# The last expert layer of a four-layer kernel, with its tokens sorted by expert

## The chip, the cores and the metric

The kernel runs on the eight cores of one Trainium2 chip, the same program on each. A core has a matrix engine (TensorE, here PE, its weight loads PEld), a vector engine (VectorE, DVE), an engine for functions of one operand (ScalarE, ACT), a general one (GpSimd, POOL) and one that issues DMAs (SyncE, SP). The metric is the time on the device of the slowest core, in microseconds, and less is better. Times are medians of several runs.

## The reference

Four layers follow each other. Each normalises x, computes a mixer s and a gate g from it, and adds s * g to x. The change touches the gate of the last one: a mixture of 8 experts of width 512, of which each token takes 2, and a shared expert of width 256.

```python
def _L3_ffn_ref(x, gate_w, gate_k, up_k, down_k, sh_gate, sh_up, sh_down):
    E, K, D, F, FS = 8, 2, 128, 512, 256
    xt = x.reshape(-1, d)
    scores = jax.nn.softmax(xt @ gate_w.T, axis=-1)
    topk_w, topk_i = jax.lax.top_k(scores, K)
    combine = (jax.nn.one_hot(topk_i, E) * topk_w[..., None]).sum(axis=1)
    g = jnp.einsum('nd,edf->enf', xt, gate_k)
    u = jnp.einsum('nd,edf->enf', xt, up_k)
    eo = jnp.einsum('enf,efd->end', jax.nn.silu(g) * u, down_k)
    y = jnp.einsum('end,ne->nd', eo, combine)
    shared = jax.nn.silu(xt @ sh_gate) * (xt @ sh_up) @ sh_down
    return y + shared
...
g = _silu(_L3_ffn_ref(xn, ...)); x = x + s * g
```

The mixer s of this layer is causal attention with 16 heads of 8 over 1024 tokens of a batch. There are four batches.

## The kernel before

Two cores share a batch. In the last layer each core owns 512 of the 1024 tokens as queries (TQ = 512), in the columns of tiles with the 128 features in the partitions. P is 128 and CH is 512, one bank of PSUM in fp32.

The last layer has three stages. `project_rotary` makes queries and keys, splits each into three bf16 parts, stores them to a scratch in DRAM and, in between, computes the router (`Router`): logits, softmax, the two largest of 8, and a weight for each token and expert. `attend` does attention and all experts together. `finish_attention` divides, multiplies by the output weights and writes the result. Between stages all engines meet at a border.

The experts (`Experts`, from line 1757) are cut into 34 blocks of width 128: two shared ones and four for each of the 8 experts. Every block is computed for all 512 tokens: a gate and an up matmul of 512 columns in fp32 (`tensor_gate`, L1859), tanh on ACT (L1885), two operations on DVE (L1899 and L1909) that make silu(gate) * up, on POOL a product with the token's weight for this expert, spread over all partitions (`gpsimd_weigh`, L1928), and a down matmul (`tensor_down`, L1875) that adds all blocks up in one bank. The weights of a token that did not choose the expert are zero. The weights of the blocks, 6.7 MB, are loaded by SP from `e3_w`.

Attention works on 16 heads, four at a time, in four passes. For each head PE first computes its scores in six tiles (L2587), only so that DVE finds each row's maximum (L2689 with the causal mask `hide`, L2694 without). POOL splits the maximum into three bf16 parts (L2545 to L2550), PE turns them (L2578), DVE copies them (L2683), and POOL moves them by DMA into rows of the query operand (L2558). In the pass itself PE computes scores anew for eight groups of keys (L2604, and L2607 adds the mask), ACT takes the exponential (L2649), and PE multiplies by the values (L2621).

`attention_order` writes the order of all this down by hand: every engine follows one list of events. A "find" is one tile of a maximum, or a "turn". A lead of finds for four heads and a bit comes first, and then the finds of the next four heads run between the scores of a pass. "slot" entries say where expert blocks may stand; the blocks are spread evenly over the weights of the slots. LEAD_ROTARY = (4, 2, 3) gives the lead's slots twice the weight of one in a pass. A block's down comes two blocks later. Gate and up results and the tiles of the finds share a ring of three PSUM banks (`Ring`), taken and given back in the order of the list.

## Time and profile before

| | us |
|---|---|
| median of three runs | 1115.95 |
| lowest and highest | 1113.73 and 1117.01 |
| the profiled execution | 1111.81 |
| its span, slowest core | 1110.0 |
| the other cores' spans | 1104.8 to 1109.2 |
| PE busy | 985.6 (89%) |
| DVE busy | 690.8 (62%) |
| ACT busy | 516.2 (47%) |
| POOL busy | 265.9 (24%) |

The span runs from the first to the last instruction of a core. Busy time of PE is modelled, because its matmuls are pipelined: the means of single matmuls overlap, and rates are better read from how far apart their starts lie. An fp32 matmul appears as two records. The shares are means over all four layers; the last one begins at about 887 us.

### The profile page before, as it was taken

To read this page: it belongs to the slowest core of one execution; us is meant where nothing else is said; L and a number is where in the kernel's file an instruction comes from. 1 tells how busy PE (TensorE), PEld (TensorE's weight loads), DVE (VectorE), ACT (ScalarE), POOL (GpSimd) and SP (SyncE) were. 2 spreads that over 40 slices of the span, in tenths; PEclk is the share of its full clock that TensorE was granted. 3 is DMA by queue.
4 is the path that set the end of the run, shared out by engine and by line. 5 is a ranking of instruction groups with operands and counts; after the bars stand their busy time and mean duration, and the time that the engine had idled before them with its cause. 6 is when DMAs were issued, how large, how long until landed. Compare 5 with 4: busy or idle time off the path is not lost.

```text
span 1110.0 us, 12175 instructions; the slowest of 8 cores (1104.8 to 1110.0 us)
## 1 busy us (share of the span) xinstructions
PE 985.6 (89%) x3814; PEld 404.1 (36%) x3814; DVE 690.8 (62%) x1206; ACT 516.2 (47%) x899; POOL 265.9 (24%) x413
## 2 busy tenths in 40 slices
PE   7878877898999999999977799999998648999994
PEld 4332222454444444444453222222222323344431
DVE  6769999684344434444456687778882456777623
ACT  4456666513335333533354365556567331344551
POOL 0037676310000000000003423232231012444421
PEclk9988999999999999999998689999999778999997
DMA  4309000004987776777244164000000257300000
GB/s 115 79 0 278 8 1 0 3 1 100 270 210 151 152 151 140 146 156 153 50 100 106 32 117 99 6 7 6 6 6 6 74 143 219 141 1 6 7 5 15
DMA packets 28929, 90.61 MB, mean 82 GB/s; under 512 B 9817, under 2 KB 12698, under 8 KB 21586
## 3 DMA queue, kind: packets, MB, share of 16 engines
q1 hardware_dynamic: 26824, 88.87, 33.9%
q10 hardware_dynamic: 504, 0.80, 0.3%
q8 instruction: 30, 0.49, 0.2%
q0 software_dynamic: 1536, 0.16, 0.1%
q14 instruction: 35, 0.29, 0.1%
HBM read 84.26 MB, written 3.82 MB: 79 GB/s over the span
## 4 chain that ended last, share of the span: by engine, by line
PE 63%; DVE 13%; issue 7%; ACT 7%; POOL 4%; DMA 3%; SPq 2%; PEld 1%; POOLq 0%; PEldq 0%; ACTq 0%; DVEq 0%
PE f_pg L1337 13%; PE f_acc L1307 13%; PE a_acc L2621 7%; PE a_ring L1859 6%; PE a_ring L2587 6%; PE a_score L2604 6%; PE a_e_acc L1875 4%; DVE ms_hs L797 3%; ACT ms_decay L741 2%; DVE a_mx L2694 2%; PE l_prod L1071 1%; ACT ms_c_sb L746 1%; ACT a_prob L2649 1%; DMA e_qst<-scratch2q 1%; SPq L2503 1%
## 5 line engine op out<-in xcount | busy, mean ns | idle before, releaser
L2649 ACT ACTIVATE a_prob<-a_score 128x512 f32<-128x512 f32 (+3 forms) x384 | 183.5, 546 | 115.1 <-PE a_score L2604 76.2
L2694 DVE TENSOR_REDUCE a_mx<-a_ring 128x1 f32<-128x512 f32 x288 | 186.4, 684 | 39.4 <-PE a_ring L2587 38.0
L1390 ACT ACTIVATE f_sg<-f_pg 128x512 f32<-128x512 f32 x162 | 95.2, 597 | 155.7 <-PE f_pg L1337 154.3
L1462 DVE TENSOR_TENSOR f_hid<-f_slot,f_sg 128x512 f32<-128x512 f32 x120 | 82.7, 692 | 122.8 <-PE f_acc L1307 110.6
L2587 PE MATMUL a_ring<-e_kst,e_qst 72*128 72x512 bf16 x352 | 133.9, 394 | 17.2 <-DMA e_qst<-scratch3q 5.1
L2604 PE MATMUL a_score<-e_qst,e_kst 75*128 75x512 bf16 (+3 forms) x384 | 133.3, 363 | 6.5 <-ACT a_prob L2649 4.9
L1337 PE MATMUL f_pg<-xn,early 128*128 128x512 f32 x216 | 111.8, 603 | 3.8 <-SPq L81 3.8
L1307 PE MATMUL f_acc<-f_hid,early 128*128 128x512 f32 x216 | 110.3, 592 | 0.0
L2060 POOL MEMSET vst<- 128x2048 f32 x2 | 3.6, 1804 | 378.7 <-PEq L81 341.1
L2621 PE MATMUL a_acc<-a_prob,vst 128*32 128x512 f32 (+3 forms) x768 | 93.8, 561 | 0.1
L2587 PEld LDWEIGHTS a_ring<-e_kst,e_qst 72*128 72x128 bf16 x352 | 34.7, 100 | 127.1 <-DVE a_mx L2694 65.3
L774 POOL TENSOR_TENSOR ms_hc<-ms_hs,ms_c_sb 128x1024 f32<-128x1024 f32 x31 | 73.0, 2358 | 31.7 <-DVE ms_hs L797 30.7
L1859 PE MATMUL a_ring<-xn_own,e_w 128*128 128x512 f32 x136 | 69.1, 632 | 2.2 <-DVE a_mx L2689 1.5
L1899 DVE SCALAR_TENSOR_TENSOR e_sg<-e_th,a_ring 128x512 f32<-128x512 f32 x42 | 28.9, 688 | 67.4 <-ACT e_th L1885 67.4
L1885 ACT ACTIVATE e_th<-a_ring 128x512 f32<-128x512 f32 x42 | 25.1, 597 | 86.1 <-PE a_ring L1859 81.1
L690 PE MATMUL ms_p_y<-ms_hc,ident 128*128 128x512 f32 x124 | 60.3, 609 | 3.0 <-POOL ms_hc L774 2.2
L1337 PEld LDWEIGHTS f_pg<-xn,early 128*128 128x128 f32 x216 | 41.2, 193 | 57.6 <-issue 56.7
L741 ACT ACTIVATE ms_decay<-delta,a_neg 128x512 f32<-128x512 f32 x64 | 43.9, 687 | 39.0 <-DVE ms_hs L797 39.0
L1307 PEld LDWEIGHTS f_acc<-f_hid,early 128*128 128x128 f32 x216 | 41.0, 190 | 51.7 <-issue 50.9
L1928 POOL TENSOR_TENSOR e_hid<-e_prod,wide 128x512 f32<-128x512 f32 x36 | 45.6, 1270 | 51.5 <-DVE e_prod L1909 51.4
L2604 PEld LDWEIGHTS a_score<-e_qst,e_kst 75*128 75x128 bf16 x384 | 37.3, 99 | 54.4 <-ACT a_prob L2649 21.5
L1875 PE MATMUL a_e_acc<-e_hid,e_w 128*128 128x512 f32 x96 | 50.5, 607 | 6.1 <-POOL e_hid L1928 6.1
(380 smaller groups left out, 1436.4 us busy)
## 6 DMA issues: line engine op xcount, KB each, us to landing
f_slot<-table SPq DMA_DIRECT2D x60, 512.0 KB, 7.1
r_slot<-table SPq DMA_DIRECT2D x20, 512.0 KB, 7.4
e_w<-in_e_w SPq DMA_DIRECT2D x10, 768.0 KB, 12.7
early<-in_e_w SPq DMA_DIRECT2D x6, 1152.0 KB, 17.4
wide<-table SPq DMA_DIRECT2D x48, 128.0 KB, 6.2
f_late<-in_e_w SPq DMA_DIRECT2D x3, 1152.0 KB, 22.6
wide<-table SPq DMA_DIRECT2D x8, 256.0 KB, 6.2
e_qst<-scratch2q SPq DMA_DIRECT2D x9, 192.0 KB
```

Of the source, the lines that this page charges most:

```text
L774: pool.tensor_tensor(hc[:, m % BUF, :], hs[:, m % BUF, :], c_sb[:, m % 2, :], ALU.mult).then_inc(hc_ready, 1)
L1307: pe.matmul(acc[:, c, :], weight(r, 1), hid[:, k % BUF, :], start=(r == 0), stop=(r == NB - 1)).then_inc(down_mm, 1)
L1337: pe.matmul(pg[:, k % GATES, :], weight(r, 0), cut(xn, c), start=True, stop=True).then_inc(gate_mm, 1)
L1390: act.activation(sg[:, k % BUF, :], pg[:, k % GATES, :], ACT.Silu).then_inc(sg_ready, 1)
L1462: dve.tensor_tensor(hid[:, k % BUF, :], experts.slot(n)[:, r % QUAD, :], sg[:, k % BUF, :], ALU.mult).then_inc(hid_ready, 1)
L1859: pe.matmul(ring.bank(entry), self.w[:, r, i, :], self.xn[:, c * CH:(c + 1) * CH], start=True, stop=True).then_inc(ring.filled, 1)
L1875: pe.matmul(self.acc[:, :], self.w[:, r, 2, :], src, start=(r == 0), stop=(r == self.NB - 1)).then_inc(self.down_mm, 1)
L2587: mm = pe.matmul(slot[:, 0:k1 - k0], qst[0:ROWS, h, q0:q0 + P], kst[0:ROWS, h, k0:k1], start=True, stop=True)
L2604: mm = pe.matmul(slot[:, 0:CH - lo], kst[:, h, g * P:(g + 1) * P], qst[:, h, qc * CH + lo:(qc + 1) * CH], start=True, stop=True)
L2621: mm = pe.matmul(acc[32 * hh:32 * hh + 32, lo:CH], vst[:, g, h0 + hh, :], prob[:, g % 2, hh, lo:CH], start=(g == 0), stop=(g == KT - 1), s ...
L2649: act.activation(prob[:, g % 2, hh, lows[g]:CH], score[:, n % NSC, 0:CH - lows[g]], ACT.Exp, scale=scale).then_inc(prob_ready, 1)
L2694: dve.tensor_reduce(mx[:, hh, qt, half:half + 1], slot[:, 0:k1 - k0], AX.X, ALU.max).then_inc(ring.emptied, 1)
```

## The change

The last experts are no longer computed for all tokens. A core has 512 tokens with two experts each, 1024 pairs. The pairs are sorted by expert into tiles of 128 slots. Since an expert's last tile may be part empty, up to 15 tiles are needed, and 15 are always computed.

- PE counts with five small matmuls how many tokens chose each expert before a given token, and turns the tokens (`tensor_begin`). DVE makes from this the slot of each pair and the expert of each tile (`vector_begin`, 18 small operations).
- POOL scatters each token's row twice to its slots in DRAM by indirect DMA (8 of them), and SP reads the sorted rows back (`sync_rows`). The slots are zeroed in the stage before.
- POOL gathers, for each tile, the 768 KB of its expert's weights by an indirect DMA over 128 rows of 6 KB, into six buffers, three tiles ahead (`gpsimd_weights`). Only the two shared blocks are loaded as before.
- For each tile PE turns the 128 rows (`tensor_xturn`), DVE copies them, and PE does gate and up in four matmuls of 128 columns each, so that ACT and DVE still see 128x512. The down is four matmuls of 128 columns; DVE copies the result and SP stores it to a second table in DRAM.
- After the last tile POOL fetches each token's two rows with 8 indirect DMAs (`gpsimd_fetch`). DVE weighs and adds them (`vector_collect`), and PE turns and adds them to the shared part (`tensor_collect`), in the list just ahead of the last sum of attention.
- The order has 22 steps: 17 for blocks and tiles, 1 empty before the first tile and 4 after the last. LEAD_ROTARY becomes (4, 1, 3). The weights' table, its spreading over the partitions and the weighing on POOL are gone. `hide` and `mask` are loaded in the stage before.

```diff
+    TILES, BUFS, AHEAD = 15, 6, 3
+    PRE, POST = 1, 4
...
+    def gpsimd_weights(self, pool, ring, t):
+        if t >= self.BUFS:
+            ring.wait_filled(pool, ("y", t - self.BUFS))
+        pool.indirect_dma_start(self.ew[:, t % self.BUFS, :], None, self.io["e3_k"],
+                                bass.IndirectOffsetOnAxis(ap=self.rows[:, t:t + 1], axis=0)
+                                ).then_inc(self.ew_in[t % self.BUFS], 16)
+
+    def gpsimd_begin(self, pool, ring):
+        pool.wait_ge(self.rows_ready, 1)
+        self.gpsimd_weights(pool, ring, 0)
+        pool.wait_ge(self.index_ready, 1)
+        pool.wait_ge(self.tok_ready, 1)
+        pool.wait_ge(self.zeroed, 16)
+        for i in range(2):
+            for t in range(self.router.TT):
+                pool.indirect_dma_start(self.slots_in, bass.IndirectOffsetOnAxis(ap=self.index[:, i, t:t + 1], axis=0),
+                                        self.tok[:, t, :], None).then_inc(self.scattered, 16)
+        for t in range(1, self.AHEAD):
+            self.gpsimd_weights(pool, ring, t)
+
+    def gpsimd_fetch(self, pool):
+        pool.wait_ge(self.ys_out, 16 * self.TILES)
+        for i in range(2):
+            for t in range(self.router.TT):
+                pool.indirect_dma_start(self.back[:, i * self.router.TT + t, :], None, self.slots_out,
+                                        bass.IndirectOffsetOnAxis(ap=self.index[:, i, t:t + 1], axis=0)
+                                        ).then_inc(self.fetched, 16)
...
+    def tensor_gate(self, pe, ring, k):
+        if not self.is_tile(k):
+            return super().tensor_gate(pe, ring, k)
+        t = k - self.shared
+        pe.wait_ge(self.ew_in[t % self.BUFS], 16 * (t // self.BUFS + 1))
+        ring.wait_emptied(pe, ("xt", t))
+        for i, entry in enumerate((("gate", k), ("up", k))):
+            ring.wait_free(pe, entry)
+            for b in range(4):
+                mm = pe.matmul(ring.bank(entry)[:, b * P:(b + 1) * P], self.weights(t, i, b), self.xt[:, t % 2, :],
+                               start=True, stop=True, skip_group_check=True)
+            mm.then_inc(ring.filled, 1)
+
+    def tensor_down(self, pe, ring, k):
...
+        ring.wait_free(pe, ("y", t))
+        for b in range(4):
+            mm = pe.matmul(ring.bank(("y", t))[:, 0:P], self.slot(k)[:, b * P:(b + 1) * P], self.weights(t, 2, b),
+                           start=(b == 0), stop=(b == 3))
+        mm.then_inc(ring.filled, 1)
...
+    def tensor_collect(self, pe):
+        TT = self.router.TT
+        for t in range(TT):
+            pe.wait_ge(self.mixed, t + 1)
+            mm = pe.matmul(self.acc[:, t * P:(t + 1) * P], self.mix[:, t, :], self.io["sb_ident"][:, :], start=False,
+                           stop=True, skip_group_check=True)
+        mm.then_inc(self.collect_mm, 1)
...
             def _(sp):
                 stacks.sync_ones(sp)
                 side.load(sp, 0, EARLY_PARTS)
+                side.sync_consts(sp)
                 split.sync_move(sp, stacks)
...
-LEAD_ROTARY = (4, 2, 3)
+LEAD_ROTARY = (4, 1, 3)
...
                 if causal:
-                    load(sp, hide_in, [(hide[:, :], io["hide"])])
-                    load(sp, mask_in, [(mask[:, :, :], io["mask"])])
-                if causal:
-                    router.sync_store(sp)
-                    router.spread(sp)
-                    for hg in range(1, NG):
+                    stacks.load(sp, 1)
+                    side.sync_rows(sp)
+                    for hg in range(2, NG):
                         stacks.load(sp, hg)
...
+                if causal:
+                    side.gpsimd_begin(pool, ring)
                 for e in order:
-                    if e[0] == "find" and finds[e[1]][0] == "tile" and finds[e[1]][2] == tiles[-1]:
+                    if e[0] == "xturn" and e[1] + side.AHEAD < side.TILES:
+                        side.gpsimd_weights(pool, ring, e[1] + side.AHEAD)
+                    elif e[0] == "fetch":
+                        side.gpsimd_fetch(pool)
+                    elif e[0] == "find" and finds[e[1]][0] == "tile" and finds[e[1]][2] == tiles[-1]:
                         split_maxima(finds[e[1]][1])
```

## Rows read from the trace of the kernel before

**Rows 1.** The page's head: the span of the slowest core, and of all.

```profile
span 1110.0 us, 12175 instructions; the slowest of 8 cores (1104.8 to 1110.0 us)
```

**Rows 2.** Busy time by stretch: us, then PE, PEld, DVE, ACT, POOL, clock, DMA.

```profile
906.80:915.50 8.70, 2.08 (x7) 0.81 (x7) 0.09 (x1) 0.59 (x1) 0.00 (x0) 0.50 0.52 113
915.50:961.70 46.20, 39.56 (x91) 15.09 (x92) 30.91 (x77) 6.57 (x11) 16.28 (x32) 0.91 0.70 215
961.70:995.90 34.20, 33.95 (x188) 15.17 (x187) 25.33 (x65) 16.02 (x38) 14.82 (x35) 1.00 0.01 2
995.90:1026.80 30.90, 30.90 (x188) 13.87 (x187) 22.66 (x59) 15.20 (x38) 12.54 (x30) 1.00 0.03 6
1026.80:1059.50 32.70, 32.31 (x188) 14.45 (x187) 20.47 (x50) 15.80 (x39) 13.20 (x26) 1.00 0.03 6
1059.50:1091.10 31.60, 29.94 (x165) 12.18 (x163) 8.33 (x13) 15.69 (x39) 7.63 (x6) 1.00 0.03 5
1091.10:1110.00 18.90, 5.05 (x17) 1.75 (x16) 7.21 (x11) 1.20 (x2) 1.26 (x1) 0.68 0.08 21
```

**Rows 3.** Chain of work that ended last, 884 to 1110 us: start, us, what.

```profile
909.94 5.48 DMA a_hide<-in_hide
915.54 0.43 DVE a_ring L2689
1001.48 1.72 PE a_ring L1859 x4
```

**Rows 4.** Groups by shape, 905 to 1097 us: line, engine, tiles, count | busy, mean ns | idle.

```profile
L1875 PEld LDWEIGHTS a_e_acc<-e_hid,e_w 128*128 128x128 f32 x64 | 11.9, 190 | 16.5 <-issue 13.8 <-POOL e_hid L1928 2.7
L1909 DVE SCALAR_TENSOR_TENSOR e_prod<-a_ring,e_sg 128x512 f32<-128x512 f32 x34 | 23.5, 692 | 5.6 <-PE a_e_acc L1875 2.0 <-DVE e_sg L1899 0.4 <-PE a_ring L1859 0.4
L1899 DVE SCALAR_TENSOR_TENSOR e_sg<-e_th,a_ring 128x512 f32<-128x512 f32 x34 | 23.4, 688 | 50.9 <-ACT e_th L1885 50.9
L2689 DVE CUSTOM_DVE_ANT_0 a_ring<-a_ring,a_hide 128x512 f32<-128x512 f32 x32 | 22.5, 703 | 1.5 <-PE a_ring L2587 1.1
L2694 DVE TENSOR_REDUCE a_mx<-a_ring 128x1 f32<-128x512 f32 x32 | 22.0, 689 | 6.1 <-PE a_ring L2587 5.8
L2689 DVE CUSTOM_DVE_ANT_0 a_ring<-a_ring,a_hide 128x256 f32<-128x256 f32 x32 | 13.7, 428 | 9.7 <-DMA a_hide<-in_hide 8.6 <-PE a_ring L2587 1.0
L2558 POOL DMA_DIRECT2D e_qst<-a_mrow x16 | 9.8, 612 | 20.6 <-DVE a_mrow L2683 20.3 <-issue 0.2
L2689 DVE DVE_READ_ACCUMULATOR2_ANT a_mx<- 128x1 f32 x64 | 9.1, 142 | 0.0
```

**Rows 5.** Timeline of PE, 560 to 574 us: start, us, line, what, count.

```profile
564.50 3.73 PE L159 MATMUL f_pg<-average 128*128 128x128 f32 x32
```

**Rows 6.** Timeline of DVE, 902.3 to 906 us: first and last of a run of 19.

```profile
902.36 0.19 DVE L1666 TENSOR_REDUCE e_total<-e_sc 128x4 f32<-128x32 f32 x1
...
905.31 0.19 DVE L1720 TENSOR_TENSOR e_weight<-e_cand,e_above 128x32 f32<-128x32 f32 x1
```

**Rows 7.** DMA view, 886 to 1110 us: queue 0, then issues with KB and us to landing.

```profile
q0 software_dynamic: 512, 0.05, 0.2%
e_w<-in_e_w SPq DMA_DIRECT2D x8, 768.0 KB, 14.1
e_qst<-a_mrow POOLq DMA_DIRECT2D x16, 3.0 KB, 1.7
out_x<-x_own SPq DMA_DIRECT2D x2, 128.0 KB, 1.7
```

**Rows 8.** Timeline of ACT: groups of four heads' exponentials, start and us.

```profile
1064.71 2.06 ACT L2649 ACTIVATE a_prob<-a_score 128x512 f32<-128x512 f32 x4 [1.46 <-PE a_score L2607]
1067.23 1.64 ACT L2649 ACTIVATE a_prob<-a_score 128x384 f32<-128x384 f32 x4 [0.45 <-PE a_score L2607]
...
1077.02 1.21 ACT L2649 ACTIVATE a_prob<-a_score 128x256 f32<-128x256 f32 x4 [1.35 <-PE a_score L2607]
1078.95 1.21 ACT L2649 ACTIVATE a_prob<-a_score 128x256 f32<-128x256 f32 x4 [0.72 <-PE a_score L2607]
```

More of the change, by code:

```diff
@@ L1876, in tensor_down, with wait_spent @@
                   ).then_inc(self.down_mm, 1)
+    def wait_spent(self, eng, ring, j):
+        if self.is_weighted(j):
+            eng.wait_ge(self.hid_ready, self.weighted(j + 1))
+        else:
+            eng.wait_ge(self.down_mm, j + 1)
     def scalar_gate(self, act, ring, k):
@@ L1904, in vector_gate @@
         if j >= 0:
-            if self.is_weighted(j):
-                dve.wait_ge(self.hid_ready, self.weighted(j + 1))
-            else:
-                dve.wait_ge(self.down_mm, j + 1)
+            self.wait_spent(dve, ring, j)
         dve.scalar_tensor_tensor(out=self.slot(k), in0=ring.bank(("up", k)), scalar=0.5,
@@ L2466, in attend @@
         side.acc = ps("e_acc", [P, CH])
-        finds, order = attention_order(NPASS, [CH - lo + 300 for lo in lows], tiles, side.N, side.NB, side.early, len(side.products) > 2, *lead)
+        steps = side.N + side.PRE + side.POST if causal else side.N
+        finds, order = attention_order(NPASS, [CH - lo + 300 for lo in lows], tiles, steps, steps if causal else side.NB,
+                                       side.early, side.early > 0, *lead)
+        if causal:
+            order = side.events(order)
         entries = []
@@ L2473, in attend @@
                 entries += [("gate", e[1]), ("up", e[1])]
+            elif e[0] == "xturn":
+                entries.append(("xt", e[1]))
+            elif e[0] == "down" and causal and side.is_tile(e[1]):
+                entries.append(("y", e[1] - side.shared))
         ring = Ring(ps, sem, RING, entries)
         side.pairs = score
-        mx_set, mask_in = sem("mx_set"), sem("mask_in")
+        mx_set = sem("mx_set")
         max_ready, pool_steps, mparts_ready = sem("max_ready"), sem("pool_steps"), sem("mparts_ready")
@@ L2484, in attend @@
         if causal:
-            mask = sb("mask", [P, HALVES, P], BF16)
-            hide, hide_in = sb("hide", [P, CH], BF16), sem("hide_in")
+            mask, mask_in, hide, hide_in = side.mask, side.mask_in, side.hide, side.hide_in
         STORES = 2 * GH * 16
@@ L2535, in _ @@
                         store(e[1])
+                    elif e[0] == "down" and causal:
+                        side.sync_down(sp, ring, e[1])
                 for i in range(2):
@@ L2615, in add_up @@
                         pe.wait_ge(acc_read, it)
+                    elif g == 0 and causal:
+                        pe.wait_ge(side.tok_ready, 1)
                     elif g == 0:
@@ L2638, in _ @@
                         side.tensor_down(pe, ring, e[1])
+                    elif e[0] == "xturn":
+                        side.tensor_xturn(pe, ring, e[1])
+                    elif e[0] == "collect":
+                        side.tensor_collect(pe)
                     elif e[0] == "rows":
@@ L2667, in _ @@
                         side.scalar_gate(act, ring, e[1])
-                    elif e[0] == "down" and e[1] % side.NB == side.NB - 1:
+                    elif e[0] == "collect":
+                        side.scalar_collect(act)
+                    elif e[0] == "down" and not causal and e[1] % side.NB == side.NB - 1:
                         side.scalar_sum(act, e[1] // side.NB)
@@ L2728, in _ @@
                         side.vector_gate(dve, ring, e[1])
+                    elif e[0] == "xturn":
+                        side.vector_xturn(dve, ring, e[1])
+                    elif e[0] == "down" and causal:
+                        side.vector_down(dve, ring, e[1])
+                    elif e[0] == "collect":
+                        side.vector_collect(dve)
                     elif e[0] == "gather":
```

209 lines of the change are left out of this document (203 added, 6 removed).

## The prediction, made before the change was run

> **What bounds the kernel now.** I read the stretch table first. The change touches only the last layer, so only what lies behind 886 us matters. The span is 1110.0 us [rows 1]. The last attention stage runs from about 907 us to 1091 us, and 18.9 us of tail follow [rows 2]. In the four passes (961.7 to 1091.1 us) PE is busy 127.1 of 129.4 us at the full granted clock, while DVE has 76.8, ACT 62.7 and POOL 48.2 [rows 2]. PE bounds the passes. In the lead before them (915.5 to 961.7) PE has 39.6 of 46.2 us. Ahead of that lies a hole: from 906.8 to 915.5 PE has 2.1 us. The chain of waits names what ends it: the load of the tile `hide` leaves at 909.94 and lands 5.5 us later, and DVE's first maximum begins at 915.54 [rows 3].
>
> Of PE's work the experts are the largest part. A gate and up pair over 512 columns is four records in 1.72 us, so 0.86 us for each fp32 matmul [rows 3]. A block has three, 2.58 us, and 34 blocks have 87.7 us. By the written order 11 of them lie in the lead and 6, 5, 6 and 6 in the four passes.
>
> **PE work removed and added.** Away go 32 blocks, 82.6 us. In come 15 tiles, each of 12 matmuls of 128 columns and a transpose. The nearest row is 32 records of 128 by 128 by 128 fp32 in 3.73 us [rows 5]. They repeat one operand, but a weight load precedes each. Two records make one matmul, so 0.23 us each; 12 are 2.8 us, with the transpose 2.95, and 15 are 44 us. By columns alone the matmul would take a quarter of 0.86, 0.215 us, which is the lower bound; the upper one is a load that hides nothing (below). Counting (5 small matmuls), four transposes ahead and four matmuls at the end add some 2 us. PE loses about 36 us. That is what can be won; the rest of the sum is where it goes.
>
> The Trainium skill ("TensorE: Matmul & The Clock Gate", section on Fast Weight Load) has a rule that speaks against small tiles: fp32 weights get no fast load, so a short matmul can be held by its load. The row [rows 5] gives 0.117 us for a record of 128 columns and agrees that such a load costs no more than the pass beside it; if instead load and pass followed each other, it would be the fourth rival.
>
> **DVE.** The maxima take 22.5, 13.7, 22.0 and 9.1 us for 16 heads [rows 4], 4.2 us a head, and two small operations of about 0.2 us bring it to 4.6. A block costs 0.69 twice [rows 4]. A tile costs those plus two copies of 128x128 out of PSUM, which I take as 0.2 each, between 0.19 for 128x32 [rows 6] and 0.43 for 128x256 [rows 4]: 1.8 us. So a pass with four or five tiles gives DVE about 26 us: it is no longer far behind PE.
>
> **POOL.** The 32 weighings go (POOL is no bound). In their place stand 31 indirect DMAs: 8 scatters and 15 weight gathers, and 8 fetches at the end. No row shows one. The nearest is POOL's plain DMA of the maxima, 0.61 us to issue [rows 4], 512 packets for 16 of them, 32 each [rows 7]. Lower bound 0.61. Upper bound by what it moves: it covers 12 partitions, an indirect one 128, so up to 6.5 us. I take 1.2 us, twice the row and nearer to it, because an issue has a fixed part, which the upper bound multiplies by ten with the rest; this is the weakest number here. Call it x.
>
> **Front.** `hide` and `mask` are now loaded a stage earlier, so the 5.5 us transfer leaves the path. What is late next is DVE: 18 small operations in a row for the slot numbers stand ahead of its first maximum. The router's 19 such operations ran from 902.36 to 905.50, 0.165 each [rows 6], so 3.0 us; they begin when PE has counted, about 909 (five small matmuls from 906.8 at the half clock it has there, 0.50 [rows 2]). DVE starts at 912.5 instead of 915.5: gain 3.0. The new loads and the zeroing of 0.98 MB lie ahead of SP's stores of the split queries and keys and replace 1.15 MB of expert weights: nothing, and one or two us if they hold up the stores.
>
> **Lead.** It now holds two shared blocks and one tile, not 11 blocks. DVE has 4 heads and four of the six tiles of the fifth (21.1 us), three gates (4.1) and the amounts (1.3): 26.5 us. It is the bound. A new wait comes in: POOL issues 8 scatters and 2 gathers before it splits the maxima of head 0. 912.3 + 10x + 1.4 for the split is 925.7; PE's turn of head 0 stands in order, and DVE would reach it at 912.5 + 4.6 + 2.7 (four tiles of head 1) + 1.4 (a gate) = 921.2. Behind it every find is queued on PE and DVE starves, 4.5 us. The passes begin at 912.5 + 26.5 + 4.5 = 943.5, not 961.7: gain 18.2, which contains the 3.0. PE is lightly used there and its clock may stay at 1.2 GHz; finds of twice 0.2 us still hide behind 0.7 on DVE.
>
> **Passes 0 to 2** held 17 blocks (43.9 us of PE) and hold 13 tiles (38.4). They took 97.8 us [rows 2]; I keep their idle and subtract: 92.3. They end at 1035.8, gain 5.5.
>
> **Pass 3 and the end.** It held 6 blocks. Now it has one tile's gates and three tiles' downs. Groups of exponentials with no expert between begin 2.5 us apart for 512 columns and 1.9 for 256 [rows 8]; from these I take 2.5, 2.5, 2.4 and 2.3 for the first four, 6.6 for the last four. The last tile's down comes after group 4: 1035.8 + 9.7 + 1.9 (gates) + 2.8 (downs) = 1050.2. Unhindered, the last sum would come 6.6 us later, 1056.8, where it was 1091.1. But PE's collect stands before it, in order, and waits for a chain: copy 0.3; store by SP, 0.6 and 1.7 to land (as the output's [rows 7]); 8x of fetches on POOL, 9.6; 1.7 to land; DVE 1.0; PE 1.0. That makes 1066.1. So 9.3 us are given back. The new tanh of the sum lies before the read of the last sum on ACT, 0.6, and I add 0.7 for a clock that has fallen during the wait (the tail already shows 0.68 [rows 2]). The end stands 23.7 us earlier than now.
>
> On the fetches the Trainium skill ("DMA: Bandwidth & Descriptors", section on the anatomy of a DMA) has a fixed 2.0 us plus 0.15 for 64 KB; that is an estimate of 2.15 us for the last fetch to arrive, and the sum would be some 0.4 us longer by it. No row shows such a fetch.
>
> **Weights** are no wait by my sum: 11.8 MB in place of 6.7, each 768 KB gather issued three tiles (some 20 us) ahead, where 768 KB took 14.1 to land in a queue of eight [rows 7]. The maxima's own DMA now shares POOL's queue with them; its 1.7 us may become some 5. Nothing by my sum, up to 3 us at each of three pass starts.
>
> **Sum.** 18.2 + 5.5 is 23.7 by the start of pass 3; pass 3 gives another 10.6 (31.6 [rows 2] less 21.0), the collect takes 9.3 and 1.3 back: 23.7. The profiled execution took 1111.8 us, 1.8 more than its span, so it would take 1088.1. The median of the three runs is 1115.95, 4.1 above it; 1115.95 - 23.7 gives **1092 us**.
>
> **Rivals.**
> Slower: the indirect DMA is dear. x counts 10 times in the lead and 8 times at the end, so each us costs 18. The gain is gone at x = 1.2 + 23.7/18 = 2.5 us. At 3.5 the time is 1134, at 6.5 it is 1188. For it: 128 separate addresses, no row. Against: 32 packets in 0.61. Chance 0.16.
>
> Passes bound by order: DVE waits 50.9 us for ACT's tanh over 34 blocks, 1.5 each [rows 4]. If that wait stays while DVE has 26 us of work, a pass with 4.3 tiles takes 26 + 6.5 = 32.5 or more; three take 98, no gain there (5.5 lost), and with late maxima (9) the time is 1107. For it: three ring banks, and two more ring entries a tile. Against: those waits came from PE being late. Chance 0.15.
>
> Cheap DMAs: at x = 0.61 the lead's wait falls from 4.5 us to nothing and the end's by 4.7: 1083. Chance 0.08.
>
> The load is not hidden: a record takes 0.19 for its load [rows 4] and 0.11 for its pass, 0.6 a matmul; 180 of them cost 66 us more, about 1150 once what waits hide is taken off. Against it stands the row of 3.73 us [rows 5]. The same end if the rows gathered weren't ready. Chance 0.03.
>
> The forecast has 0.58.
>
> **Chances.** The measurement can tell about 0.3%, 3.3 us. Faster than 1112.6: forecast 0.58, cheap 0.08, most of the order case 0.10, together 0.76. Within: 0.07, 0.05 of the order case and 0.02 of the dear DMAs (x near 2.4). Slower: 0.17, the rest of those and the load that isn't hidden. The range reaches from 1078 (cheap DMAs and less idle in the passes) to 1120 (x near 2.7): below and above it I leave 0.2.
>
> **What would show it.** DVE's first maximum near 912.5; the first exponential near 943; 15 gates of eight matmuls at about 1.9 us each; a gap of 4 to 5 us before the first turn, released by POOL; the last sum preceded by a PE wait of about 10 us, ended by DVE's mix, itself by the fetch. POOL's issue spans give x directly. Wrong if x is over 2, if PE's matmuls of 128 columns take over 0.3 us, or if PE waits for gathered weights.

## The result, and the profile after

The changed kernel is faster: its time over that of the kernel before is 0.9877, with a 95% interval of 0.9847 to 0.9907. On a median of 1116.43 us for the kernel before (measured again beside it) that is 13.7 us, some 1102.7 us, where 1092 was forecast. The plain median of its four runs is 1144.01, because in two of them the cores of one die ran slow, at a lower granted clock, and these the comparison leaves out. The profiled execution took 1102.84 us.

The page's head, which answers to [rows 1]:

```profile
span 1101.0 us, 12533 instructions; the slowest of 8 cores (1092.4 to 1101.0 us)
```

The stretches of the same core (4) answer to [rows 2]: us, then PE, PEld, DVE, ACT, POOL, granted clock, DMA share and GB/s. The borders are the ends of the same stretches, found in this trace: the count of tokens, the first maximum, the end of the wait for head 0's maxima, the starts of the four passes, the last sum, the end.

```profile
908.60:915.20 6.60, 4.71 (x19) 3.71 (x19) 3.17 (x19) 0.60 (x1) 1.08 (x1) 0.50 0.58 124
915.20:929.90 14.70, 6.32 (x13) 2.03 (x14) 6.87 (x20) 0.60 (x1) 10.79 (x15) 0.62 0.64 172
929.90:952.30 22.40, 18.75 (x47) 7.93 (x48) 15.16 (x48) 1.19 (x2) 6.65 (x20) 0.58 0.75 216
952.30:984.30 32.00, 30.35 (x247) 18.95 (x246) 22.72 (x65) 15.31 (x36) 10.77 (x28) 1.00 0.33 106
984.30:1017.70 33.40, 32.82 (x283) 22.59 (x281) 24.42 (x71) 15.80 (x39) 12.77 (x34) 1.00 0.37 118
1017.70:1046.40 28.70, 28.30 (x254) 19.27 (x252) 19.55 (x55) 14.81 (x38) 7.15 (x21) 1.00 0.27 89
1046.40:1082.80 36.40, 23.14 (x174) 14.11 (x172) 4.18 (x13) 12.88 (x34) 8.25 (x9) 0.76 0.10 24
1082.80:1101.00 18.20, 3.08 (x13) 1.20 (x12) 6.68 (x10) 1.19 (x2) 0.00 (x0) 0.50 0.08 22
```

The three middle passes look as before: PE is busy nearly all the time at the full clock. Everything odd lies at the two ends. In the lead the clock is 0.50 to 0.62, where the kernel before had 0.91, and in the stretch of pass 3 and the collect PE has 23 of 36 us.

The chain of waits through the lead, on the same core (start, us, what), shows POOL's indirect DMAs one after the other, and then PE and DVE in turn:

```profile
914.09 1.08 POOL e_d_ew L2107
915.17 0.31 issue
915.48 1.04 POOL slots3x L2120
916.51 0.30 issue
916.82 0.97 POOL slots3x L2120
...
927.02 0.95 POOL e_d_ew L2107
928.00 0.28 POOL a_neg L2841
929.88 0.55 PE a_ring L2889
...
932.48 2.07 PE a_ring L1859 x2
...
939.57 1.75 PE a_e_acc L2170 x2
...
946.92 3.76 PE a_ring L2160 x16
950.67 1.71 PE a_e_acc L2170 x2
952.38 0.36 PE a_score L2906
```

From the first gather at 914.09 to POOL's split of the maxima at 928.00 there are 11 indirect DMAs, 1.26 us each: 0.97 for the instruction and 0.30 until the next. The view of waits names what this costs PE ahead of head 0's turn, and what the end costs it:

```profile
PE a_e_acc L2211 <- DVE e_d_mix L2203: 10.3, 1, 10.3
...
PE a_ring L2880 <- POOL a_mparts L2846: 7.1, 1, 7.1
```

To see all cores and not only the slowest, I took from each core's trace three starts: the first maximum on DVE, the first exponential and the last exponential on ACT. They cut the last layer into four parts. Medians over the eight cores, in us:

| | first maximum at | lead, to the first exponential | passes, to the last exponential | from there to the end | span |
|---|---|---|---|---|---|
| before | 914.0 | 46.7 | 125.9 | 21.9 | 1108.1 |
| changed | 914.5 | 36.6 | 116.0 | 30.8 | 1097.8 |

So the lead gives 10.1 us, the passes 9.9, the end takes 8.9 back, and the front gives nothing. The starts of a core's first maximum scatter most (908.2 to 915.9 here); the lead scatters by 2 us, the passes by 4.5, the end by 0.3; the experiments are read in the same way, by parts, because a part shows more than the sum.

### The profile page after: what moved, and what is told of

Its sections match the earlier page's. It is cut to its first block, busy times and chain, and to the rows that moved or that the text cites. A ratio compares the mean times of both kernels' runs of the same rounds, so it can differ in the third digit from the quotient of the medians.

```text
span 1101.0 us, 12533 instructions; the slowest of 8 cores (1092.4 to 1101.0 us)
## 1 busy us (share of the span) xinstructions
PE 958.5 (87%) x4017; PEld 419.4 (38%) x4017; DVE 679.6 (62%) x1234; ACT 507.6 (46%) x882; POOL 257.7 (23%) x413
## 4 chain that ended last, share of the span: by engine, by line
PE 59%; DVE 14%; issue 10%; ACT 7%; POOL 5%; DMA 2%; SPq 1%; POOLq 1%; ACTq 0%; PEld 0%; PEldq 0%; DVEq 0%
PE f_pg L1337 13%; PE f_acc L1307 13%; PE a_acc L2925 6%; PE a_ring L2889 6%; PE a_score L2906 5%; DVE ms_hs L797 3%; PE a_ring L2160 2%; ACT ms_decay L741 2%; DVE a_mx L3008 2%; PE a_e_acc L1875 1%; PE l_prod L1071 1%; ACT ms_c_sb L746 1%; PE a_ring L1859 1%; PE a_score L1809 1%; PE a_ring L2176 1%
## 5 line engine op out<-in xcount | busy, mean ns | idle before, releaser
L3008 DVE TENSOR_REDUCE a_mx<-a_ring 128x1 f32<-128x512 f32 x288 | 186.4, 683 | 38.7 <-PE a_ring L2889 37.4
L1337 PE MATMUL f_pg<-xn,f_late 128*128 128x512 f32 x108 | 55.1, 592 | 0.0
L1462 DVE TENSOR_TENSOR f_hid<-r_slot,f_sg 128x512 f32<-128x512 f32 x40 | 27.2, 692 | 44.4 <-PE f_acc L1307 30.2
L1307 PE MATMUL f_acc<-f_hid,f_late 128*128 128x512 f32 x108 | 54.3, 592 | 0.0
L2854 POOL DMA_DIRECT2D e_qst<-a_mrow x48 | 29.6, 616 | 95.5 <-DVE a_mrow L2997 95.2
L1892 ACT ACTIVATE e_th<-a_ring 128x512 f32<-128x512 f32 x25 | 14.9, 597 | 69.3 <-PE a_ring L1859 35.6
```

Of the source, the lines that this page charges most:

```text
L1307: pe.matmul(acc[:, c, :], weight(r, 1), hid[:, k % BUF, :], start=(r == 0), stop=(r == NB - 1)).then_inc(down_mm, 1)
L1337: pe.matmul(pg[:, k % GATES, :], weight(r, 0), cut(xn, c), start=True, stop=True).then_inc(gate_mm, 1)
L1462: dve.tensor_tensor(hid[:, k % BUF, :], experts.slot(n)[:, r % QUAD, :], sg[:, k % BUF, :], ALU.mult).then_inc(hid_ready, 1)
L3008: dve.tensor_reduce(mx[:, hh, qt, half:half + 1], slot[:, 0:k1 - k0], AX.X, ALU.max).then_inc(ring.emptied, 1)
```

## The experiments

There are twelve, all against the same kernel before. Unless a line says something else, each starts from the changed kernel.

### POOL's indirect DMAs spread over the lead

```diff
-        self.gpsimd_weights(pool, ring, 0)
...
+        self.jobs = [("scatter", i, t) for i in range(2) for t in range(self.router.TT)]
+        self.jobs += [("weights", 0, t) for t in range(self.AHEAD)]
+        self.gpsimd_jobs(pool, ring, 3)
...
                         split_maxima(finds[e[1]][1])
+                        if causal:
+                            side.gpsimd_jobs(pool, ring, 3)
```

> The changed kernel with one edit: POOL issues only three of its scatters before the maxima of head 0, and the other jobs three at a time after the maxima of each head (five scatters, then three weight gathers). In the changed kernel PE waits 7.1 us for the split maxima of head 0, and the first exponential comes at 952.8 us where I had forecast 943.5. Theory A (the queue of ten indirect DMAs, 1.27 us each, makes the wait): the wait falls to under 1.5 us, the first exponential comes 6 to 9 us earlier, and the kernel is 6 to 9 us faster than the changed one (ratio to the kernel before about 0.981 instead of 0.988). Theory B (PE's clock, 0.58 in the lead, and not the wait costs the lead its time): PE stays lightly used and the clock low, so of the 7 us only some 3 show at the first exponential. If scattered rows come too late for the first tile, PE waits at its turn instead and nothing is won.

Measured: 0.9928 [0.99, 0.9957]. The lead is 31.6 us instead of 36.6, so POOL's hold on head 0 is worth 5.0 us. But the passes take 125.1 us instead of 116.0. On core 2 the waits from 908 to 960 have a new one:

```profile
PE a_score L2913 <- DMA e_qst<-a_mrow: 8.0, 2, 5.4
```

and the chain there holds one transfer of the maxima, 3 KB, that took 15 us:

```profile
940.99 15.16 DMA e_qst<-a_mrow
```

The weight gathers, which had been early, and SP's loads of the sorted rows and of two groups of stacks, issued from 930.95 to 943.83, now fill the same time in which the maxima of heads 2 and 3 must land; this run alone doesn't tell which of the two does it. PE idles, and its clock falls in the first pass as well (0.57 from 948 to 964). The wait was moved, and moved to a dearer place.

### Dummy products while PE waits for head 0

```diff
                     if what == "turn":
+                        if causal and n == 0:
+                            keep_clock(pe, score[:, 0, :], io["sb_ident"], 20)
                         pe.wait_ge(mparts_ready, n + 1)
```

> The changed kernel with one edit: 20 matmuls of 128x128x128 fp32 into a free bank on PE just before it waits for the split maxima of head 0, so PE works while it waits. Their results are not used. Theory B (the low clock costs the lead its time): the wait itself stays, but from 930 us on the granted clock is near 1.0 instead of 0.58, the gate and up pairs of the two shared blocks take 1.7 us instead of 3.5, the first tile 1.8 instead of 3.8, and the first exponential comes 4 to 6 us earlier. Theory A (the wait is all of it): no change, or 1 to 2 us slower where the extra work outlasts the wait.

Measured: 0.9906 [0.9872, 0.994], lead 35.9 us, passes 117.3: the same as the changed kernel. On core 2 the clock was 1.00 from 924 to 932, and 0.50 to 0.53 again from 932 to 948, when PE had only the finds to do.

### The collect behind the last sum

```diff
-                if e[1] == S - 1:
-                    out.append(("collect",))
...
+            elif e[0] == "gather":
+                out += [("collect",), e]
```

> The changed kernel with one edit: the collecting of the experts' rows is placed after the last sum of attention in every engine's list, not ahead of it. In the changed kernel PE waits 10.3 us at 1070.5 for it, and the last sum, the copy of it, eight stores of SP (5 us) and their landing (2 us) follow. If the wait was on the path that sets the end: the last sum comes at about 1070.5, the stores are issued while the rows are being fetched, and the stage ends with the gate at about 1084.5, 5 to 7 us earlier than now; the kernel is 5 to 7 us faster than the changed one. If SP's stores slow the fetches down, or the stage ends with something else, less than 3 us.

Measured: 0.9823 [0.979, 0.9857], 6 us less than the changed kernel. Lead and passes are as they were (36.2 and 115.9); the end is 24.2 us instead of 30.8, on each core within 0.2. PE's last sum, its copy and the stores of SP now run beside the fetches. The chain on core 2 still ends with the fetches:

```profile
1071.43 0.94 POOL e_d_back L2130
1072.37 0.30 issue
1072.67 1.23 DMA e_d_back<-slots3y,e_d_index
1073.90 1.24 issue
1075.14 0.88 DVE e_d_mix L2199 x4
1076.02 0.27 DVE e_d_mix L2203
1076.29 0.04 issue
1076.33 2.09 PE a_e_acc L2211 x8
```

### `hide` and `mask` loaded a stage earlier, in the kernel before

```diff
                 side.load(sp, 0, EARLY_PARTS)
+                load(sp, side.hide_in, [(side.hide[:, :], side.io["hide"])])
+                load(sp, side.mask_in, [(side.mask[:, :, :], side.io["mask"])])
                 split.sync_move(sp, stacks)
...
-                if causal:
-                    load(sp, hide_in, [(hide[:, :], io["hide"])])
-                    load(sp, mask_in, [(mask[:, :, :], io["mask"])])
```

> The kernel before with one part of the change alone: the tiles hide and mask are loaded in the stage before. Theory (the 5.5 us load was what the first maximum waited for): DVE starts its first maximum at about 910, when the queries and keys have landed, not at 915.5; the kernel is 3 to 5.5 us faster than before, ratio 0.995 to 0.997. Rival: the lead is bound by PE at a low clock, so most of this time is lost again and the ratio is within 0.999 to 1.001.

Measured: 0.9969 [0.9942, 0.9996], 3.5 us. The first maximum comes at 909.8 instead of 914.0, and all later parts are as before (46.1, 125.9, 21.8). The wait for `hide` [rows 3] was real and goes with this edit alone. In the changed kernel the first maximum is at 914.5 all the same. Counted from where the last store of the keys leaves, which differs by several us from core to core, the first maximum comes 13.6 us later in the kernel before, 9.1 here and 11.8 in the changed kernel (medians). So the count on PE and the 18 operations on DVE take back 2.7 of the 4.5; the rest is that this store itself left 2.3 us later than before on the changed kernel's cores.

### The maxima's DMA from SP instead of POOL

```diff
-                    ring.wait_emptied(pool, ("turn", n, None))
+            ring.wait_emptied(eng, ("turn", n, None))
...
-                    pool.dma_start(rows, mrow[:, n % GH, :]).then_inc(mrow_in[n % GH], 16)
+            eng.dma_start(rows, mrow[:, n % GH, :]).then_inc(mrow_in[n % GH], 16)
...
+                    elif causal and e[0] == "find" and finds[e[1]][0] == "turn":
+                        move_maxima(sp, finds[e[1]][1])
```

> The changed kernel with one edit: the DMA that moves a head's maxima into the query stack is issued by SP, in the order of events, and not by POOL. Queue theory (POOL's DMA of the maxima waits behind the big weight gathers in POOL's own queue): its landing falls from 3.8 us (core 4; 2.8 on core 2) to about the 1.7 us of the kernel before, PE's wait of 1.6 us ahead of pass 3 goes, the clock stays up there and tile 14's gate takes 1.8 instead of 3.8 us: 3 to 5 us faster than the changed kernel, ratio to the kernel before 0.984. Rival (the 16 DMA engines themselves are busy with the gathers, whichever queue issues): landing stays at 3 to 4 us, ratio 0.988. Second rival (SP holds the maxima up behind a store of slots or sums that comes ahead of it in its order): PE waits longer at the pass starts, ratio 0.990 or more.

Measured: 0.9893 [0.9861, 0.9925], as the changed kernel. The passes are 1.2 us shorter (114.8), the lead 0.8 longer (37.4). On core 4 PE still waited at the start of pass 3, 1.1 us instead of 1.6. And on core 2 SP came to the first maxima only at 944.79, behind the loads of the sorted rows and of the stacks in its order, and the first then took 9 us to land:

```profile
944.79 9.14 DMA e_qst<-a_mrow
```

The queue that carries the maxima is not decisive by itself. What stands ahead of them is, as the runs below show.

### Spread, and the maxima from SP

The two edits above together; SP loads the sorted rows, and the stacks of head groups 2 and 3, ahead of head 2's maxima.

```diff
+                    elif causal and e[0] == "find" and finds[e[1]][0] == "turn":
+                        if finds[e[1]][1] == 2:
+                            side.sync_rows(sp)
+                            for hg in range(2, NG):
+                                stacks.load(sp, hg)
+                        move_maxima(sp, finds[e[1]][1])
```

> The scatters and gathers on POOL spread over the lead (3 ahead of head 0's maxima, then 3 behind each head's) as in the run of spread POOL work, and the maxima's DMAs on SP; SP loads the sorted rows between the maxima of heads 1 and 2. Queue theory: the new wait of the spread run (PE 9.3 us for the maxima's DMAs, landing 5.0 us) goes with the queue, landing about 1.7 us; the first exponential comes some 27 to 29 us after the first maximum, at 942 to 944, and the kernel is 6 to 8 us faster than the changed one: ratio 0.981. Rival (the clock is what the lead goes by: PE has too little to do among the finds, so it stays near 1.2 GHz whatever POOL does): first exponential at 946 or later, ratio 0.985 to 0.988.

Measured: 1.0013 [0.9991, 1.0036]. Neither theory had this: the whole gain is gone. The lead is short (31.5), the passes take 132.5 us. The chain on core 2:

```profile
938.80 3.77 PE a_ring L2165 x16
942.59 0.49 DVE e_hid L1913
943.07 16.01 DMA e_qst<-a_mrow
959.13 0.61 PE a_score L2916
```

and busy time by stretch on that core, the last two columns being the DMA share and GB/s:

```profile
928.00:940.00 12.00, 8.48 (x24) 3.13 (x23) 9.64 (x35) 0.00 (x0) 6.04 (x14) 0.63 0.83 236
940.00:945.00 5.00, 5.00 (x18) 3.34 (x18) 1.38 (x2) 0.77 (x2) 0.00 (x0) 0.53 1.00 261
945.00:960.00 15.00, 1.40 (x8) 0.64 (x6) 1.52 (x4) 1.07 (x3) 2.00 (x6) 0.60 0.62 175
```

The 16 DMA engines are full up to 945 and busy 0.62 of the time from there to 960, where PE has 1.4 of 15 us. My edit had put about 1 MB of rows and 1.7 MB of stacks ahead of 3 KB that PE needs.

### The same, with dummy products behind the finds

```diff
                         find(e[1])
+                        if causal and 1 <= finds[e[1]][1] <= 3:
+                            pe.wait_ge(side.tok_ready, 1)
+                            keep_clock(pe, acc, io["sb_ident"], 2)
```

> As the run with spread POOL work and the maxima on SP, and besides PE makes two 128x128 fp32 products that nobody reads behind each score product of heads 1 to 3 in the lead (44 in all, 0.22 us each at 2.4 GHz, 0.44 at 1.2), so that it is never idle for long there. Clock theory: the granted clock stays near 1.00 from 925 to 945, the gates and downs there take half the time, the first exponential comes 2 to 4 us earlier than without them: ratio 0.978. Rival (the lead is bound by VectorE's maxima, 0.43 to 0.70 us each, and PE's slow clock hides under them): clock up, first exponential within 1 us, ratio as without. Second rival (the products themselves cost more than the clock gives back, since at 1.2 GHz two take 0.88 us, longer than a maximum): 3 us or more slower.

Measured: 1.001 [0.9993, 1.0028]; lead 30.8, passes 135.0. The clock was 1.00 from 924 to 940 on core 2, and the lead is only 0.7 us shorter than without. PE then waits for the transfer of the maxima here too, so the run can't show what the clock gives.

### The same without the products, with the collect last

> As the run with spread POOL work and the maxima on SP, and the collect behind the last sum on PE and DVE, which alone gave 6 us. If the two gains are in different places they add: 12 to 14 us faster than the changed kernel, ratio 0.975. If the lead's gain is given back (passes bound by the planner's order and a clock that falls elsewhere), 0.982, as the late collect alone.

Measured: 0.9959 [0.9935, 0.9983]. The end is 24.2 us, as in the first run with a late collect, 6.5 less than without; the passes are 133.8. The two ends are independent: the late collect is worth 6 us whatever the lead does.

### Loads moved out of the way of the maxima

```diff
-                    stacks.load(sp, 1)
-                    side.sync_rows(sp)
-                    for hg in range(2, NG):
+                    for hg in range(1, NG):
                         stacks.load(sp, hg)
...
+                        if finds[e[1]][1] == 2:
+                            side.sync_rows(sp, 0)
+                        move_maxima(sp, finds[e[1]][1])
+                        if finds[e[1]][1] == 3:
+                            side.sync_rows(sp, 1)
+                            side.sync_rows(sp, 2)
```

> As the run with spread POOL work and the maxima on SP, but SP starts the loads of the stacks of head groups 2 and 3 at the stage's start, loads only the first third of the sorted rows ahead of head 2's maxima and the rest behind head 3's. Theory of the order in the queue and of full DMA engines (the maxima's 3 KB waited 14 to 19 us since 1 MB of rows and some 2 MB of stacks were ahead of them on SP, while the weight gathers filled the engines too; from 920 to 932 they stood nearly idle): the landing of heads 2 and 3 is under 6 us, the first exponentials run through from about 945 without the gap of 12 us, and the kernel is 14 to 20 us faster than with the loads late: ratio 0.982 to 0.988. Rival (the three weight gathers alone, 2.3 MB in 8 us, fill the engines, whatever SP has queued): the gap stays at 6 us or more, ratio 0.993 or above.

Measured: 0.9869 [0.9819, 0.9919], 16 us less than with the loads in the way. The passes are 114.6 us instead of 132.5, and no core has a gap there. The weight gathers are the same three in both; so it was what stood ahead of the maxima on SP, and not the gathers alone. The lead is 34.3 us, with 29.9 to 39.0 on single cores: PE waits 1.7 to 10.3 us for the sorted rows, the longest on core 7, where the last scatter and behind it the load of the rows land late:

```profile
924.55 6.87 DMA slots3x<-e_d_tok,e_d_index
931.43 10.71 DMA wide<-slots3x
```

Less this wait the lead is 28.0 to 30.0 us, 28.8 at the median.

Against the changed kernel nothing is won by the whole set of three edits (0.9877).

### Loads out of the way, and dummy products

> The run before this one, with two 128x128 fp32 products that nobody reads behind each score product of heads 1 to 3 in the lead. They held the granted clock at 1.00 from 924 to 940 in the last such run, where it stood at 0.50 to 0.92 without them, but there the DMA set the end of the lead. If now the clock sets it, pass 0 starts 2 to 4 us earlier: ratio 0.003 lower than without them. If VectorE's maxima or a DMA still set it: no difference, within 0.0015.

Measured: 0.986 [0.9817, 0.9904]; lead 32.8 us (29.8 to 36.3), passes 113.9. A difference of 0.0009 to the run before it can't be told from none. The lead is shorter only because PE waits less for the sorted rows (0.7 to 5.9 us); less this wait it is 30.6 us at the median, 1.8 more than without the products.

The cores of this run differ in one thing more. On cores 0, 1 and 6 the gates of tile 0, behind the last products, still ran at the full clock, in 1.96 us, and the lead less the wait is 28.9, 29.9 and 29.0 us. On the other five they took 3.20 to 3.62 us, and it is 30.4 to 31.2.

### All of it, with the collect last

> The run before this one with the collect behind the last sum. The 6 us that this gave alone add to the gain of the lead, since the collect waits only for POOL's eight fetches: ratio 0.974 to 0.980, below the 0.9823 of the late collect alone. If the lead's edits give nothing of their own: 0.982.

Measured: 0.9784 [0.9738, 0.9829], within what was expected: lead 32.2, passes 113.8, end 24.2. It has the lowest ratio of all, 24 us under the kernel before and 10 under the changed one. Of the 10, 6 are the late collect's. The other 4 are not certain: the interval of this run overlaps with that of the late collect alone (0.979 to 0.9857).

### Dummy products ahead of head 0 and behind the finds of the changed kernel

```diff
                     if what == "turn":
+                        if causal and n == 0:
+                            keep_clock(pe, score[:, 0, :], io["sb_ident"], 20)
...
                         find(e[1])
+                        if causal and 1 <= finds[e[1]][1] <= 3:
+                            pe.wait_ge(side.tok_ready, 1)
+                            keep_clock(pe, acc, io["sb_ident"], 2)
```

> The changed kernel with PE kept at work through the whole lead: 20 products of 128x128 fp32 that nobody reads ahead of head 0's transpose (while PE waits for POOL), and two behind each score product of heads 1 to 3. The changed kernel has 36.6 us between the first maximum and the first exponential (median of its cores), 31 were forecast. Clock theory (the lead was mis-sized since PE fell to 1.2 GHz there): clock at 1.00 from 924 to the end of the lead, 36.6 us become 33 or less, ratio 0.984. Rival (VectorE's maxima and the waits for POOL and the DMA set the lead, PE's slow stretches lie beside them): clock up, 36 us or more, ratio as the changed kernel's 0.9877.

Measured: 0.9895 [0.9869, 0.9921], lead 37.2 us: no gain. Busy time by stretch on core 2, first of this kernel:

```profile
924.00:944.00 20.00, 19.43 (x136) 15.83 (x134) 12.76 (x38) 0.60 (x1) 8.09 (x23) 1.00 0.87 216
```

and the same stretch of the changed kernel, with the one after it:

```profile
924.00:944.00 20.00, 14.35 (x32) 4.55 (x33) 13.79 (x46) 0.60 (x1) 7.47 (x25) 0.59 0.79 211
944.00:949.40 5.40, 5.40 (x21) 3.79 (x21) 1.38 (x2) 0.62 (x2) 0.59 (x1) 0.52 0.62 174
```

The clock stood at 1.00, a gate and up pair took 1.72 us instead of 3.5 and a shared down 0.86 instead of 1.75. But PE is now busy 19.4 of 20 us, and DVE does no more than without. And the products ended too early for the largest piece: from 944 to 952.4 the clock was 0.80 on average, and tile 0's gates, which begin at 947.19, took 3.16 us (2.81 to 3.62 over the cores, 3.76 without products). So these products buy nothing. The run does not show what a full clock would give without them, since they take PE's time themselves, nor with the clock held to the end of the lead, as was intended.

## Why the prediction was right, and where it missed

The direction, the order of the gain and many of the mechanisms held; the size of the lead did not. 23.7 us were forecast and 13.7 measured (10.3 between the spans of the two profiled executions, medians of cores). By parts, with the forecast's own terms:

| | forecast | measured |
|---|---|---|
| front, to the first maximum | -3.0 | +0.5 |
| lead, to the first exponential | -15.2 | -10.1 |
| passes and end together | -16.1 + 10.6 | -9.9 + 8.9 |
| sum | -23.7 | -10.6 |

**PE work and small matmuls: right.** A tile's 16 records for gate and up take 1.78 to 2.02 us in the passes, 0.11 to 0.13 a record, near the 0.117 of [rows 5], and its down 0.89. The group has

```profile
L2160 PE MATMUL a_ring<-e_d_xt,e_d_ew 128*128 128x128 f32 x240 | 33.5, 298 | 0.4 <-issue 0.4
```

and the mean of 298 ns overlaps the next record; the distance of the starts is what counts. The load isn't visible beside its pass. The rival in which it isn't hidden would have given 0.30 a record or more, and is refuted. On Fast Weight Load (the Trainium skill, "TensorE: Matmul & The Clock Gate"), whose rule is that fp32 weights get none, the trace shows that here it costs nothing.

**The price of an indirect DMA: right.** x was 1.2; it is 1.26 in the lead and 1.25 at the end, and the rivals of a dear one (2.5 and more) and a cheap one (0.61) are refuted. I counted ten ahead of head 0; there are eleven, because the gather for tile 0 comes first. POOL began at 914.1 and not at 912.3, and was free at 928.0 and not at 924.3.

**Front: missed, by 3.5 us.** The loads of `hide` and `mask` bring some 4.2 us, as the run with them alone shows. From the border, where SP's last wait ends (906.70 before and 908.62 after on core 4), to the first maximum it is 6.6 us on every core, where the kernel before had 8.3 to 9.3. So the stage itself gained about 1.9, and not 3.0. The count is six small matmuls, not the five that I wrote, and takes until 911.56 at the clock of 0.50 where I had 909, and the 18 operations take 3.6 us with the gap behind them, not 3.0 (909 and 3.0 also make 912.0, where my sum went by 912.5). The rest is that the border came 2.6 us later, at the median of the cores. Stores held up behind the new loads, for which I had allowed one or two us, are not the cause: from the start of the last store of the keys to the border it is 4.9 to 5.6 us before and 4.9 to 5.5 after. What delays the start of that store is not shown; it scatters over 5.5 us between the cores of the kernel before, and over 8 after.

```profile
911.56 0.20 DVE L2068 COPY e_d_pos<-a_e_acc 128x40 f32<-128x40 f32 x1 [4.54 <-PE a_e_acc L2048]
...
915.20 0.43 DVE L3003 CUSTOM_DVE_ANT_0 a_ring<-a_ring,e_d_hide 128x256 f32<-128x256 f32 x1
```

**Lead: the step that failed.** I took DVE as its bound, 26.5 us of work, and added 4.5 for POOL's hold on head 0: 31.0. The hold is there, and the spread run prices it at 5.0. The failed step is the sentence that DVE is the bound, and with it that PE at 1.2 GHz hides behind DVE. For the finds, which are shorter on PE than on DVE, it holds in most places. DVE's busy time in the lead was only 22.0 us (6.87 and 15.16 in the stretches above); for the other 15.1 it waited, 6.0 of them for head 0's turn and 9.1 for PE and ACT. The chain names the pieces: 2.07 us of a shared pair, a shared down 1.75, tile 0's gates 3.76 and the other shared down 1.71, 9.3 us in all, each standing in PE's order ahead of the finds that DVE needs or of the first scores. On core 2, in the last 5.4 us before the first exponential, PE is busy throughout at 0.52, and DVE has 1.4. At the clock of the kernel before, these pieces would be half as long (the row of 1.72 us for a pair in [rows 3]; here four records take 3.5), which is 4.6 of the 5.6 us that the lead came out too long. That is worked out from rows, and no edit shows it: the four runs with dummy products held the clock for as long as these lasted and won 1.5 us at most, and that by a shorter wait for the sorted rows. Nearest to a test come the cores of one of them: where tile 0's gates ran at the full clock, they took 1.2 to 1.7 us less, and the lead less its wait was about 1.7 us shorter (29.0 against 30.7, medians of three and five cores). Whether less work, a different place for the tile's gates or real work for PE would win it, stays open.

**Passes: nearly right.** Passes 0 to 2 took 94.1 us on core 4, forecast 92.3, before 97.8. The wait in which the rival of an order that keeps its 32 us saw the bound is still there, for ACT's tanh ahead of a gate, 27.8 us over the 17 gates of the stage, and 16.2 of them over the 13 of these passes:

```profile
DVE e_sg L1906 <- ACT e_th L1892: 27.8, 17, 6.0
```

But DVE had 22.2 us of work a pass and not 26, and PE was busy 91.5 of the 94.1 us, so it was no bound; 94.1 lies nearer to the forecast than to the rival's 98.

What I called nothing, or up to 3 us a pass start, came at pass 3, and on all eight cores: PE waited 1.26 to 2.06 us there for the last head's maxima. The traffic that I feared is there in the lead, where four of these transfers took 6.3 to 7.3 us to land (1.7 in [rows 7]), but it is not the reason here: this one was issued at 1046.30 and PE went on 2.07 us later, with the DMA engines busy 0.07 of the time before it and 0.06 behind. By the timelines the reason is the order, though no run tests it. Before, a whole block stood between that head's turn and the pass, and from the turn (1056.67) to the scores that need it (1060.78) it was 4.1 us. Now only the transpose of a tile's rows stands there, and PE is ready after 1.3, while the maxima are there only after 2.9 (0.8 to the issue and 2.07). PE's timeline:

```profile
1048.37 0.61 PE L2906 MATMUL a_score<-e_qst,e_kst 75*128 75x512 bf16 x1 [1.55 <-DMA e_qst<-a_mrow]
...
1049.60 3.78 PE L2160 MATMUL a_ring<-e_d_xt,e_d_ew 128*128 128x128 f32 x16
1053.17 1.90 PE L2176 MATMUL a_ring<-e_d_ew,e_hid 128*128 128x128 f32 x8
```

The same gates took 1.98 us in the pass before: on this core the clock fell to its lower level behind the wait. It didn't do so everywhere. Core 5 waited longer and kept the full clock:

```profile
1046.41 0.39 PE L2906 MATMUL a_score<-e_qst,e_kst 75*128 75x512 bf16 x1 [1.87 <-DMA e_qst<-a_mrow]
...
1047.15 2.05 PE L2160 MATMUL a_ring<-e_d_xt,e_d_ew 128*128 128x128 f32 x16
```

Cores 1, 5 and 7 kept it (waits of 1.26, 1.87 and 1.76 us), and their passes took 114.0 to 114.6 us. The other five lost it (waits of 1.26 to 2.06), with 3.0 to 3.8 us for these gates, and took 115.5 to 118.5. So every core pays for the wait, and five took some 1 to 4 us more, of which on core 3 a wait of 2.4 us for the maxima in pass 0 is a part.

**End: the mechanism right, the term too small.** PE waits for the collect, 10.3 us, ended by DVE's mix, itself by the last fetch, as forecast. From the last tile's down (1066.05) to the last sum (1082.88) it is 16.8 us, forecast 15.9. The terms: eight fetches 1.25 apart (1.2), 2.2 us for the last to land (1.7), PE's four matmuls 2.08 (1.0). On the landing the estimate of 2.15 us by the Trainium skill ("DMA: Bandwidth & Descriptors", section on the anatomy of a DMA) stands nearer than my row of 1.7; the trace agrees with it:

```profile
1077.10 2.21 DMA e_d_back<-slots3y,e_d_index
1079.31 0.30 issue
1079.61 0.88 DVE e_d_mix L2199 x4
```

What I had too long is the stretch that hides this: 4.5 us of attention lie behind the last down, not 6.6. So 12.4 us are given back, not 9.3; the late collect gets 6.6 of them back.

**Weights: right.** PE never waited for a gathered weight: 768 KB landed in 5.6 us at the median, three tiles ahead. What they cost the maxima beside them is not shown by itself: with SP's loads out of the way no core had a gap, with the same gathers.

## What to carry to other kernels

Before a lead is priced by its busiest engine, walk once through the written order: a piece of PE work that stands ahead of the operand of that engine adds to it, whatever the busy shares say, and at half the clock where PE is lightly used. When work is taken out of an order, ask also what it used to hide: here the block taken out from behind the last turn had covered a small transfer, and each core then waited for it. When work is spread or moved to fill a wait, list every transfer of the same microseconds, and put the few KB that the matrix engine waits for ahead of the megabytes; here the wrong order cost 16 us, more than the change as a whole brought. And a result that is collected over a chain of small DMAs belongs behind the last work that doesn't need it: moving one event in the list was worth 6 us, more than all other edits to the new kernel together.

## What the runs showed of the hardware

An indirect DMA over 128 rows costs GpSimd 0.94 to 1.08 us and 0.30 until the next one, whether a row has 512 bytes or 6 KB, scatter or gather (plain one of 32 packets: 0.61 [rows 4]).

A transfer of 3 KB lands in 1.7 us on idle DMA engines, and in 9, 15 and 16 us when megabytes stand ahead of it or beside it, issued from GpSimd (15.16) as from SyncE (9.14, 16.01). Taking it to the other engine's queue alone changed nothing; reordering that queue gave 16 us. The Trainium skill ("DMA: Bandwidth & Descriptors", section "Issuing engines are not separate DMA queues") says that all issuing engines' transfers run on the same 16 DMA engines and interleave there, and that a second one saves only the time of issue; by that rule, which the run with only the queue changed bears out, the edit would be worth nothing.

TensorE's granted clock fell to its lower level (1.2 GHz) behind a wait of 1.55 us in the middle of full work on core 4, and stayed there for about 8 us, 0.58 on average from 1046.8 to 1054.8. The length of the wait doesn't tell whether it falls: at the same place in the kernel and in the same execution it stayed at 1.00 on core 5 behind a wait of 1.87 us, and fell on core 3 behind one of 1.26. In the lead it also fell between the finds, with no wait of that length ahead: 20 dummy products held it at 1.00 from 924 to 932, and when only finds followed it was at 0.50 to 0.53 until 948.
